# Run-length attention: the PE transposes issued as plain f32 matmuls by the identity

## The chip, the cores and the metric

The kernel runs on one core of a Trainium2 chip, as one program. The metric is device time in microseconds: the median of the runs of a kernel, compared with the median of the other kernel's. Matrix work runs on TensorE (PE), vector work on VectorE (DVE), activations on ScalarE (ACT), the rest on GpSimd (POOL); SyncE (SP) issues transfers.

## What is computed

The reference is a chain of six residual layers on x of shape 16 x 128 x 16 x 16, all f32: a memory lookup, a shifted convolution, run-length attention, a mixture of 16 experts, causal attention and a mixture of 8 experts. The change lies in the third, run-length attention, on 16 images of T = 256 tokens and 8 heads of 16 channels:

```python
iq = softmax((x @ wq).reshape(B, T, H, Hd) / tau)   # ik, iv likewise, tau = 0.1
a = einsum('bthd,bshd->bhts', iq, ik)
a = rosa_scan(a)             # y[r,c] = x[r,c] * (y[r-1,c-1] + 1), lower triangle
a = softmax((a + c / (r + 1)) / tau, causal)
o = einsum('bhts,bshd->bhtd', a, iv)
o = einsum('bhtd,hde->bhte', o, wo.reshape(H, Hd, Hd))
```

## The kernel before

`rosa_attention` (from line 889) holds scores with the key position s on the partitions: four tiles `held`, each 128 partitions x 64 query rows x 128 pairs of image and head. The recurrence runs along a diagonal, from row r-1 to row r, so it wants the pairs on the partitions and s along the free axis. So each query row is turned, scanned, normalised in part and turned back.

The 256 query rows go in 64 groups of 4 (`GROUP`), in quarters q = 0 to 3 of 16 groups (`PER_Q`). A row has one chunk of 128 key positions in quarters 0 and 1, and two in quarters 2 and 3 (`chunks`). `lines` is a second view of the same four tiles in which the four rows of a group are the innermost axis; an operand `lines[...][:, g, :, i]` therefore has its elements 4 floats apart, while `held[...][:, row, :]` is contiguous. The weighing at line 1111 reads `lines`, and quarter 3's scores are written in that order, since its tiles are those of quarters 0 and 1 used again.

What happens with group g:

- PE, `turn_rows(g)` (line 1061): 4 or 8 transposes of 128 x 128 f32 into PSUM `ps_row` (line 1070), once the scans of group g-2 are done.
- DVE: four scans (line 1229), each waiting for the one before, and the maximum (`top`, line 1236), queued behind the first scan of group g+1.
- POOL: `centre` (line 1323) subtracts the maximum; ACT: `exp` (line 1195).
- PE, `turn_back(g)` (line 1073), two groups later: 4 transposes for each chunk from `z` into `ps_back` (line 1085), once the buffer of two chunks earlier has been read.
- ACT (line 1180) and DVE (line 1247), in turns, copy a chunk back into `lines` times a factor.

PE's order is written out in a loop over g (line 1131): `turn_rows(g + 1)`, `weigh` for two images in eight groups of each later quarter (line 1111, 32 or 64 small matmuls), a first `score` job (line 1053, matmuls on strips of 32 rows that compute scores of later quarters), `turn_back(g - 2)`, `turn_sums` (line 1124, already a plain matmul by the identity), and a second `score` job. Before the loop PE does the first quarter's scores and `turn_rows(0)`. All other engines run loops of their own in the same order of groups; semaphores join them. `keep.ident` is the 128 x 128 f32 identity.

Of the kernel before, what the change touches and what calls it, by code (L numbers as in the profile page):

```python
# [14 lines left out]
P = 128  # L15
# [860 lines left out]
ZR = 3  # L876
# [12 lines left out]
def rosa_attention(nc, top, q_dram, keep):  # L889
# [5 lines left out]
    with ExitStack() as ctx:  # L895
# [6 lines left out]
        z = s.sb("a_z", [P, ZR, GROUP, T])  # L902
# [10 lines left out]
        ps_row = [s.ps(f"a_ps_row{i}", [P, 2, 512]) for i in range(2)]  # L913
        ps_back = [s.ps(f"a_ps_back{i}", [P, 512]) for i in range(2)]
# [85 lines left out]
        def items_before(q):  # L1000

            return sum(len(sets) for _, g, _, sets in jobs if g < PER_Q * q)
# [14 lines left out]
        def before(no):  # L1017

            return (no + 1) // 2, no // 2
# [17 lines left out]
        def _(pe):  # L1037
# [23 lines left out]
            def turn_rows(g):  # L1061
                q = g // PER_Q
                pe.wait_ge(score_held, items_before(q))
                if g >= 2:
                    pe.wait_ge(scanned, GROUP * (g - 1))
                for i in range(GROUP):
                    for k in range(chunks[q]):
                        at = (i * chunks[q] + k) * P
                        row = lines[place[q][k]][:, g % PER_Q, :, i] if q == 3 else held[place[q][k]][:, GROUP * g % QUARTER + i, :]
                        last = pe.transpose(ps_row[g % 2][:, at // 512, at % 512:at % 512 + P], row, keep.ident[:])  # L1070
                last.then_inc(row_turned, 1)

            def turn_back(g):
                q = g // PER_Q
                pe.wait_ge(exped, g + 1)
                for k in range(chunks[q]):
                    no = back_no[g, k]
                    if no >= 2:
                        a, d = before(no - 1)
                        if no % 2 == 0:  # L1080
                            pe.wait_ge(back_act, a)
                        else:
                            pe.wait_ge(back_dve, d)
                    for i in range(GROUP):
                        last = pe.transpose(ps_back[no % 2][:, i * P:(i + 1) * P],  # L1085
                                            z[:, g % ZR, i, k * P:(k + 1) * P], keep.ident[:])
                    last.then_inc(back_turned, 1)

            def weigh(q, m):
# [38 lines left out]
            for no in jobs_at(-1):  # L1128
                score(no)
            turn_rows(0)  # L1130
            for g in range(NGROUP):
                beside = jobs_at(g)
                if g + 1 < NGROUP:
                    turn_rows(g + 1)
                for q, m in sums_at(g):
                    weigh(q, m)
                for no in beside[:1]:
                    score(no)
                if g >= TURN:
                    turn_back(g - TURN)  # L1140
                for q, m in sums_at(g):
                    turn_sums(q, m)
                for no in beside[1:]:
                    score(no)
            for g in range(NGROUP - TURN, NGROUP):
                turn_back(g)
# [1983 lines left out]
```

## Time and profile before

| what | us |
|---|---|
| three runs | 1306.39, 1293.37, 1306.94 |
| median | 1306.39 |
| the profiled execution | 1306.87 |
| its span in the trace | 1304.9 |
| PE busy in the span (matmul records) | 1074.1 |
| line 1070, 384 matmul records | 64.1 |
| line 1085, 384 matmul records | 65.4 |

The span runs from the first to the last instruction of the profiled execution. PE has two kinds of records: a load of the stationary operand (PEld), and the matmul itself (PE). Records of neighbouring matmuls overlap, so that the distance between starts, not the duration, tells the rate. In a row of the timeline, "x8" is eight instructions merged, with the time from the first start to the last end.

### The profile page before, as it was taken

The numbers are of one execution on the slowest core, as the hardware profiler recorded it, in microseconds if no ns is written. First come the engines' busy times: TensorE is split into PE (matmuls) and PEld (weight loads), VectorE is DVE, ScalarE is ACT, GpSimd is POOL, SyncE is SP. The second block draws the span as 40 slices with busy tenths as digits, with TensorE's granted clock in tenths as the row PEclk, the third lists the DMA queues.
The fourth block names the chain that finished last, engine by engine and source line by source line (L and its number), as shares of the span: only waits on it lengthen the run. The fifth ranks groups of instructions, "written<-read, shape, count | busy, mean of one in ns | idle before, by whom it ended". The sixth has DMA issues, their size and how long they took to land. (4 is left out here: it accounts for less than half of the span.)

```text
span 1304.9 us, 31087 instructions
## 1 busy us (share of the span) xinstructions
PE 1074.1 (82%) x9968; PEld 906.5 (69%) x9968; DVE 803.6 (62%) x2717; ACT 662.5 (51%) x1439; POOL 563.5 (43%) x776
## 2 busy tenths in 40 slices
PE   4529787699989786787999999938899997889992
PEld 3429654588767675555999999925566665789991
DVE  6864498233577874576555555556665655578875
ACT  3522376345655653534566666514565653456651
POOL 3700144111343452114677677421236666676660
PEclk9859899557999997789999999958999997689995
DMA  2120001100000000650111111033200000232217
GB/s 81 54 48 7 7 17 48 28 14 13 16 8 10 2 2 2 257 208 13 41 50 46 46 48 46 31 105 111 69 2 22 22 24 28 66 90 71 70 47 200
DMA packets 68762, 67.65 MB, mean 52 GB/s; under 512 B 22864, under 2 KB 61392, under 8 KB 67360
## 3 DMA queue, kind: packets, MB, share of 16 engines
q1 hardware_dynamic: 58240, 44.74, 11.2%
q0 software_dynamic: 10400, 21.35, 5.2%
q8 instruction: 68, 1.11, 0.4%
q14 instruction: 54, 0.44, 0.1%
HBM read 44.65 MB, written 21.93 MB: 51 GB/s over the span
## 5 line engine op out<-in xcount | busy, mean ns | idle before, releaser
L1323 POOL TENSOR_TENSOR a_z<-a_y,a_peak 128x16 f32<-128x16 f32 (+31 forms) x64 | 67.6, 1057 | 146.8 <-DVE a_peak L1236 117.7
L1485 ACT ACTIVATE m_w_up<-m_up 128x512 f32 x150 | 94.5, 630 | 48.8 <-PE c_ps_e L1465 38.1
L2560 DVE TENSOR_REDUCE c_peak<-c_ps_s 128x2 f32<-128x256 f32 (+1 forms) x128 | 65.5, 554 | 82.0 <-PE c_ps_s L2884 81.5
L1229 DVE SCALAR_TENSOR_TENSOR a_y<-a_y,a_ps_row 128x1 f32<-128x1 f32 (+51 forms) x256 | 72.5, 283 | 59.2 <-PE a_ps_row L1070 52.4
L1488 ACT ACTIVATE m_w_down<-m_down 128x512 f32 x150 | 93.1, 621 | 18.2 <-PE c_ps_o L1475 10.1
L2377 POOL TENSOR_SCALAR_AFFINE_SELECT c_e<-c_e 128x256 f32<-128x256 f32 x128 | 49.1, 408 | 118.0 <-ACT c_e L2464 117.9
L1516 POOL DMA_INDIRECT m_xn<-xn_scratch,m_source x79 | 77.4, 980 | 49.2 <-PE m_ps_r L1455 21.1
L1521 POOL DMA_INDIRECT ys_scratch<-m_xn,m_target x79 | 77.8, 985 | 38.4 <-issue 20.9
L1085 PE MATMUL a_ps_back<-ident,a_z 128*128 128x128 f32 x384 | 65.4, 315 | 29.5 <-ACT a_held L1180 29.3
L2464 ACT ACTIVATE c_e<-c_ps_e 128x768 f32<-128x768 f32 x64 | 51.9, 811 | 74.0 <-PE c_ps_e L2909 73.9
L1536 ACT ACTIVATE m_xn<-m_ps_g 128x512 f32<-128x512 f32 x79 | 47.2, 597 | 78.8 <-PE m_ps_u L1465 77.6
L1601 POOL DMA_INDIRECT ys_scratch<-c_e,relu_xin x71 | 69.3, 977 | 40.7 <-issue 36.0
L1465 PE MATMUL m_ps_g<-m_ext,m_w_up 128*128 128x128 f32 x632 | 84.3, 277 | 0.8 <-DVE m_w_up L1551 0.8
L1465 PE MATMUL m_ps_u<-m_ext,m_w_up 128*128 128x128 f32 x632 | 84.3, 277 | 0.0
L1465 PE MATMUL c_ps_e<-m_ext,m_w_up 128*128 128x128 f32 x568 | 80.3, 287 | 2.0 <-DVE relu_ht L1636 1.9
L1636 DVE TENSOR_SCALAR relu_ht<-c_ps_e,relu_bias 128x128 f32<-128x128 f32 x284 | 79.3, 342 | 0.1
L1465 PEld LDWEIGHTS m_ps_g<-m_ext,m_w_up 128*128 128x128 f32 x632 | 77.5, 193 | 0.9 <-issue 0.9
L1465 PEld LDWEIGHTS m_ps_u<-m_ext,m_w_up 128*128 128x128 f32 x632 | 77.8, 194 | 0.0
L1085 PEld LDWEIGHTS a_ps_back<-ident,a_z 128*128 128x128 f32 x384 | 48.3, 159 | 39.8 <-issue 37.3
L1465 PEld LDWEIGHTS c_ps_e<-m_ext,m_w_up 128*128 128x128 f32 x568 | 73.6, 202 | 3.2 <-issue 2.9
L2396 POOL DMA_INDIRECT xs_scratch<-n_xn,m_slot x64 | 63.1, 986 | 20.4 <-issue 15.8
L1070 PE MATMUL a_ps_row<-ident,a_held 128*128 128x128 f32 x384 | 64.1, 310 | 2.0 <-ACT a_held L1169 1.2
(449 smaller groups left out, 3002.5 us busy)
## 6 DMA issues: line engine op xcount, KB each, us to landing
relu_xin<-xs_scratch SPq DMA_DIRECT2D x71, 64.5 KB, 1.8
m_up<-in_m_gate SPq DMA_DIRECT2D x2, 2048.0 KB, 16.1
m_up<-in_m_up SPq DMA_DIRECT2D x2, 2048.0 KB, 20.4
m_down<-in_m_down SPq DMA_DIRECT2D x2, 2048.0 KB, 25.3
m_y<-ys_scratch SPq DMA_DIRECT2D x16, 256.0 KB, 5.1
a_qx<-q_scratch SPq DMA_DIRECT2D x160, 16.0 KB, 1.7
c_rows<-ys_scratch SPq DMA_DIRECT2D x10, 256.0 KB, 3.4
xc<-in_x SPq DMA_DIRECT2D x4, 512.0 KB, 5.7
```

The costliest lines, as they stand in the source:

```text
L1070: last = pe.transpose(ps_row[g % 2][:, at // 512, at % 512:at % 512 + P], row, keep.ident[:])
L1085: last = pe.transpose(ps_back[no % 2][:, i * P:(i + 1) * P], z[:, g % ZR, i, k * P:(k + 1) * P], keep.ident[:])
L1229: dve.scalar_tensor_tensor(y[:, r % (YR * GROUP), 1:r + 2], y[:, (r - 1) % (YR * GROUP), 0:r + 1], 1.0, ps_row[g % 2][:, at // 512, at % 5 ...
L1323: pool.tensor_tensor(z[:, g % ZR, :, 0:wide], y[:, at:at + GROUP, 1:wide + 1], peak[:, g % 2, :, None].to_broadcast([P, GROUP, wide]), ALU ...
L1465: last = pe.matmul(ps[u % 2][:, k * P:(k + 1) * P], w[:, u % 2, k * P:(k + 1) * P], xt[:, u % 2, :], start=True, stop=True)
L1485: act.activation(w_up[0][:, u % 2, :], m.up[0][:, e, :], ACT.Copy).then_inc(self.placed[0], 1)
L1488: act.activation(w_down[:, u % 4], m.down[:, e], ACT.Copy).then_inc(self.down_placed, 1)
L1516: pool.indirect_dma_start(xin[:, j % XR, :], None, xs_dram, bass.IndirectOffsetOnAxis(m.source[:, j:j + 1].bitcast(U32), 0)).then_inc(load ...
L1521: pool.indirect_dma_start(ys_dram, bass.IndirectOffsetOnAxis(m.target[:, j:j + 1].bitcast(U32), 0), yout[:, j % XR, :], None).then_inc(sto ...
L1601: pool.indirect_dma_start(ys_dram, bass.IndirectOffsetOnAxis(xin[:, u, C:C + 1].bitcast(U32), 0), yout[:, u, :], None).then_inc(stored[u], 16)
L1636: dve.tensor_scalar(ht[:, u % 2, k, :], ps_up[0][u % 2][:, k * P:(k + 1) * P], bias[:, u % XR, k:k + 1], 0.0, ALU.add, ALU.max).then_inc(h ...
L2560: dve.tensor_reduce(peak[:, b % 2, tile, half, pair[0]:pair[1] + 1, HD], ps_s[:, :, 0:P] if tile == 0 else ps_s[:, :, P:SPAN], AX.X, ALU.m ...
```

## The change

Both kinds of transposes in `rosa_attention` become matmuls with the same two operands, the data as the stationary one and the identity as the moving one, each started and stopped by itself. Waits, buffers, order and everything else stay as they are. 768 instructions are touched: 384 at line 1070 and 384 at line 1085.

```diff
@@ turn_rows(g)
                     for k in range(chunks[q]):
                         at = (i * chunks[q] + k) * P
                         row = lines[place[q][k]][:, g % PER_Q, :, i] if q == 3 else held[place[q][k]][:, GROUP * g % QUARTER + i, :]
-                        last = pe.transpose(ps_row[g % 2][:, at // 512, at % 512:at % 512 + P], row, keep.ident[:])
+                        last = pe.matmul(ps_row[g % 2][:, at // 512, at % 512:at % 512 + P], row, keep.ident[:], start=True, stop=True)
                 last.then_inc(row_turned, 1)
@@ turn_back(g)
                     for i in range(GROUP):
-                        last = pe.transpose(ps_back[no % 2][:, i * P:(i + 1) * P],
-                                            z[:, g % ZR, i, k * P:(k + 1) * P], keep.ident[:])
+                        last = pe.matmul(ps_back[no % 2][:, i * P:(i + 1) * P],
+                                            z[:, g % ZR, i, k * P:(k + 1) * P], keep.ident[:], start=True, stop=True)
                     last.then_inc(back_turned, 1)
```

## Rows read from the trace of the kernel before

**Rows 1.** The page: the span, and each engine's busy time, share and instructions.

```profile
span 1304.9 us, 31087 instructions
PE 1074.1 (82%) x9968; PEld 906.5 (69%) x9968; DVE 803.6 (62%) x2717; ACT 662.5 (51%) x1439; POOL 563.5 (43%) x776
```

**Rows 2.** Table of windows: stretches of groups 4-12, 28-35, 39-41, 48-51, 52-59.

```profile
core 0: us, PE busy (x) PEld busy (x) DVE busy (x) ACT busy (x) POOL busy (x), PEclk, DMA share, GB/s
264.11:299.27 35.16, 35.16 (x217) 30.16 (x217) 10.55 (x49) 17.16 (x48) 3.62 (x9) 0.50 0.07 16
...
357.66:374.85 17.19, 13.07 (x118) 11.01 (x118) 14.95 (x44) 11.20 (x28) 7.84 (x8) 1.00 0.07 15
389.83:407.28 17.45, 17.45 (x218) 14.94 (x217) 10.84 (x31) 9.51 (x24) 5.96 (x7) 1.00 0.04 9
430.38:444.54 14.16, 8.12 (x67) 7.47 (x66) 11.59 (x24) 7.98 (x21) 6.04 (x4) 1.00 0.01 1
444.54:480.31 35.77, 34.01 (x706) 29.31 (x704) 27.44 (x61) 19.27 (x48) 17.96 (x15) 1.00 0.01 3
```

**Rows 3.** Groups by form (busy us, mean ns); timeline (start us, us) at full clock.

```profile
L1465 PE MATMUL m_ps_u<-m_ext,m_w_up 128*128 128x128 f32 x632 | 84.3, 277 | 0.0
...
404.15 1.09 PE L1085 MATMUL a_ps_back<-ident,a_z 128*128 128x128 f32 x8
...
703.00 1.06 PE L1475 MATMUL m_ps_y<-m_w_down,m_xn 128*128 128x128 f32 x8
```

**Rows 4.** Timeline of PE at half clock, in the attention and once later.

```profile
302.27 1.11 PE L1085 MATMUL a_ps_back<-ident,a_z 128*128 128x128 f32 x4
303.18 1.06 PE L1070 MATMUL a_ps_row<-ident,a_held 128*128 128x128 f32 x4
304.17 0.58 PE L1053 MATMUL a_ps_score<-a_qx,k_t 32*128 32x128 f32 x1
...
304.55 0.42 PE L1053 MATMUL a_ps_score<-a_qx,k_t 32*128 32x128 f32 x1
...
888.59 0.63 PE L2807 MATMUL c_ps_x<-c_wv,c_xt 128*128 128x128 f32 x2
```

**Rows 5.** Weight loads: a plain group's mean; line 1070 (min/median/max) in quarters 2, 3.

```profile
L1465 PEld LDWEIGHTS m_ps_u<-m_ext,m_w_up 128*128 128x128 f32 x632 | 77.8, 194 | 0.0
...
L1070 PEld LDWEIGHTS a_ps_row<-ident,a_held x88: 137/141/143, 380.4 to 427.2; 128*128 128x128 f32 x88
...
L1070 PEld LDWEIGHTS a_ps_row<-ident,a_held x123: 195/209/230, 430.9 to 492.8; 128*128 128x128 f32 x123
```

**Rows 6.** Quarter 3: line 1070's matmul records, and the timeline of all engines.

```profile
L1070 PE MATMUL a_ps_row<-ident,a_held x125: 273/283/421, 430.8 to 492.9; 128*128 128x128 f32 x125
...
437.41 1.12 PE L1070 MATMUL a_ps_row<-ident,a_held 128*128 128x128 f32 x8
...
438.85 0.98 DVE L1236 TENSOR_REDUCE a_peak<-a_y 128x4 f32<-128x800 f32 x1
...
439.91 1.52 POOL L1323 TENSOR_TENSOR a_z<-a_y,a_peak 128x800 f32<-128x800 f32 x1 [2.57 <-DVE a_peak L1236]
...
441.47 0.87 ACT L1195 ACTIVATE a_z<-a_z 128x800 f32<-128x800 f32 x1 [2.08 <-POOL a_z L1323]
...
442.24 1.25 ACT L1180 ACTIVATE a_held<-a_ps_back,a_factor 128x128 f32<-128x128 f32 x4
...
443.64 1.06 PE L1085 MATMUL a_ps_back<-ident,a_z 128*128 128x128 f32 x8 [2.08 <-ACT a_held L1180]
```

**Rows 7.** Table of windows at half clock; the timeline of PE in the second.

```profile
309.70:313.10 3.40, 3.28 (x19) 2.65 (x16) 0.62 (x3) 2.53 (x7) 0.00 (x0) 0.50 0.11 26
487.20:490.60 3.40, 2.94 (x14) 2.97 (x15) 1.59 (x4) 2.04 (x7) 1.65 (x1) 0.50 0.00 0
...
487.66 1.94 PE L1085 MATMUL a_ps_back<-ident,a_z 128*128 128x128 f32 x8 [2.50 <-ACT a_held L1180]
489.39 1.63 PE L1070 MATMUL a_ps_row<-ident,a_held 128*128 128x128 f32 x8
```

## The prediction

> **What bounds the kernel now.** I first read the page for its size: a span of 1304.9 us with PE (the matmul record) busy 1074.1 us of it [rows 1]. The change touches one stage only, the run-length attention, so I next read its stretches in the table of windows, cut at starts of turn_rows [rows 2]. The reader is to see that PE's part differs from piece to piece. From 264 to 299 us (nine groups of 3.91 us each) PE is busy 35.16 of 35.16 us, and its granted clock is 0.50, that is 1.2 GHz. From 358 to 375 us (eight groups of 2.15 us) it is busy 13.07 of 17.19 and from 390 to 407 us (three groups of 5.8 us) all of 17.45, both at 2.4 GHz. Of the last quarter (16 groups) the first four groups (430 to 445 us) have PE at 8.12 of 14.16: there a loop of waits through all engines sets the pace. The next eight (445 to 480 us) are nearly full again, 34.01 of 35.77. So an instruction that gets longer on PE costs nearly its whole amount in most of the stage, and its part in a loop in the rest.
>
> Then I read single instructions. Line 1070 and line 1085 are issued 384 times each (the code: 16 groups x 4 rows x 1, 1, 2 and 2 chunks). What one costs PE is not its duration but the distance between starts, as neighbours overlap.
>
> **The rate of a stream.** Eight plain f32 matmuls of 128x128 by 128 at the full clock take 1.06 us from first start to last end, one of them 277 ns: (1.06 - 0.277)/7 = 0.112 us apart [rows 3]. Eight transposes at line 1085 take 1.09 us, with a late first one; without that lateness they would be 0.109 apart (computed from the trace's starts, and (1.09 - 0.055 - 0.273)/7 agrees; 0.273 is one of them and 0.055 the lateness) [rows 3]. At half clock, four transposes take 1.06 us with 0.42 each, so 0.213 apart, and two plain ones take 0.63, so 0.21 apart [rows 4]. A plain matmul therefore streams at the rate of a transpose: +0.003 us at full clock, 0 at half.
>
> **The load of the weights.** Here the two kinds differ: a transpose's load record has 141 ns, a plain one's 194 [rows 5]. In a stream this hides under the matmul before it. It shows at the head of a block, where the load can't run ahead: after a wait, or after matmuls on another strip of the array. At half clock four transposes with such a head take 1.11 us against 1.06 without: +0.05 [rows 4]. A plain head there takes 0.58 against 0.42: +0.16 [rows 4]. At full clock the transposes' head is +0.055 [rows 3], the plain one's I take as +0.10, half of which is the 53 ns between the load records. So each head costs +0.11 more at half clock and +0.05 at full clock.
>
> **The strided rows of the last quarter.** For q = 3, line 1069 takes its row from `lines`, whose elements lie 4 floats apart. Its load record has a median of 209 ns there, against 141 in the quarter before [rows 5], and eight matmuls take 1.12 us, (1.12 - 0.283)/7 = 0.120 apart [rows 6]. The load has become longer than the matmul and sets the distance. This operand appears in no plain matmul before, so I bound it. Below: if the plain load reads each element once, it stays at 0.120 apart, +0. Above: the transpose's load grows by 68 ns with the stride; a plain load of contiguous data already takes 53 ns more than a transpose's, about as if 128 columns were loaded twice. If both loads pay the stride, two times 0.120 = 0.240 apart, +0.120 each. A middle value (one pays) is +0.06. I take +0.120: the two loads' difference of 53 ns is nearest to "once more the same". 16 groups x 8 = 128 such rows give up to 15.4 us on PE.
>
> **The sum.** (1) Groups 2 to 15 at half clock, PE full: one head each at turn_back, 14 x 0.108 = 1.5 us, and two of turn_rows, 0.2: +1.7. (2) The other 47 groups at full clock: about 1.5 heads x 0.05 and 4 to 16 streamed instructions x 0.003, so 0.1 a group, 4.7 in all, of which I put three quarters on the path, between PE's shares of 57% (8.12 of 14.16) and 100% in [rows 2]: +3.5. (3) Strided rows: in the eight groups where PE is full but for some 0.2 us a group, 8 x (0.96 - 0.2) = +6.1. In the eight others the loop is this: turn_rows 1.12, a scan 0.4, top 0.98, centre 1.52, exp 0.87, ACT's back 1.25, turn_back about 0.9, then turn_rows again [rows 6]. That is 7.0 us, and two groups take 7.1 (14.16/2 [rows 2]), so every second turn_rows lies in it: 8/2 x 0.96 = +3.8, and the head and streaming of its turn_back and turn_rows make it 4.1. Together 1.7 + 3.5 + 6.1 + 4.1 = +15.4 us.
>
> Nothing is removed: scans, exps, copies, scores, waits, semaphore counts and DMAs stay, and PSUM gets f32 as before. The products by 1 and 0 summed in f32 keep the output's form. The profiled execution took 1306.87 us (a span of 1304.9 and 2.0 around it), 0.5 above the median 1306.39. 1306.4 + 15.4 = 1321.8; I say 1322.
>
> Where cover goes: in the loop groups turn_rows of the other parity, now 2.0 us instead of 1.1, still fits in PE's 6.0 us idle of 14.16 [rows 2]. If it does not, the loop pays all 8 x 0.96 and the sum is 3.6 us higher.
>
> **Rivals.**
> (A) Strided plain loads are cheap (+0 to +0.06 each). For it: the plain stream already moves at 0.112, hardly under 0.120, so a read once per element would hide. Against it: the 53 ns. Time 1306.4 + 5.2 = 1312, up to 1317. Chance 0.35.
>
> (B) The clock rises earlier, the other way about. PE is full at 1.2 GHz [rows 2], about half of it with transposes: two blocks of four, 8 x 0.213 = 1.7 of 3.9 us. In the trace this lasts from the first turn_rows at 252 us to 313 us. If plain matmuls raise the clock where these transposes did not, a group falls from 3.91 to about 2.2 us (ACT, 17.16 us in nine groups [rows 2], would then be the bound at 1.9, and the light groups at full clock take 2.15 [rows 2]). 13 groups x 1.7 = 22 us saved, and the 1.7 us of cold heads too. With (3) dear: 1306.4 - 22 + 13.7 = 1298; with it cheap 1288. It decides as soon as the clock is up by about 285 us: 8 groups x 1.7 = 13.6, the whole of the other costs. Against it: from 487.2 to 490.6 us PE issued fourteen matmuls at half clock, all of them transposes of lines 1085 and 1070 (the last two of the second row start later), and the clock was full behind it [rows 7]. Before 313 us it is much the same: from 309.7 us on, PE is busy 3.28 of 3.40 us, in the timeline with hardly anything but these two lines [rows 7]; the groups ahead of that mix in scores on 32 rows. So transposes raise the clock here, and scores seem to be what does not. The Trainium skill (TensorE: Matmul & The Clock Gate, section PE-mode transpose) says that transpose mode does not count as PE being busy in the same way; by that rule (B) would be what happens, and the stretch at 487 us disagrees. Chance 0.12.
>
> (C) A plain f32 matmul costs four times a transpose. It would add 3 x 0.109 x 768 = 251 us of PE time, some 1540 us in all. The plain stream at 0.112 apart speaks against it. The same page (section Terms) calls transpose mode 4x faster for FP32; the rows here, 0.112 and 0.109, do not show it. Chance 0.01. That the two calls emit the same instructions, so that nothing changes (1306), is ruled out nearly by the 53 ns between the loads: 0.01.
>
> (D) The forecast, strided loads dear: 0.51, its own range 1315 to 1330.
>
> **How the numbers follow.** About 1% (13 us) is what a measurement can tell from no change, since the three runs before lie 13.6 us apart (1293.37 to 1306.94). Slower by over 1% needs 1319.5: most of (D) and (C), 0.47. Faster by over 1% needs under 1293.3: (B) with cheap strided loads, and a little of the scatter, 0.07. The rest, 0.46, lies within. Low end: (A) at 1312 less half the scatter, 1304. High end: all costs on the path, 1306.4 + 1.7 + 4.7 + 15.4 = 1328, and a few us of half clock more where loads thin out the matmuls, 1332.
>
> **What would show it.** Line 1085's load at 192 to 194 ns instead of 141, starts 0.112 apart; line 1070's load in the last quarter near 330 ns and starts 0.24 apart (step 3), or 209 and 0.12 (A). Groups of 3.91 us at half clock becoming 4.02. The window from 444.5 us on longer by 0.76 a group. For (B): clock 1.00 well before 313 us. The forecast is wrong if the strided load is not dear, if the clock's rise moves by several groups, or if the other parity's turn_rows enters the loop.

## The result and the profile after

The changed kernel takes 1365.99 us (median of 4 runs, 1365.0 to 1368.5) against 1306.66 us before (4 runs, 1293.4 to 1314.0). By these medians it takes 1.045 times as long; with the longest of the four runs before (1314.0) left out, the ratio of the means is 1.049, with a 95% interval of 1.041 to 1.057. The forecast was 1322 us with a range of 1304 to 1332. So the sign was right, and the size was off by a factor of almost four: +59 us instead of +15.

The kernel before has short and long executions: in a later session of 23, three took 1285 to 1286 us (mean granted clock 0.90 to 0.91) and twenty 1304 to 1318 us (0.88 to 0.89), and its profile here (1306.87 us, 0.885) is of the longer kind.

The page of the changed kernel, first the span and the engines, then the two groups of the change (busy us, mean ns; idle before):

```profile
span 1364.3 us, 32623 instructions
PE 1160.4 (85%) x10736; PEld 1005.1 (74%) x10736; DVE 805.5 (59%) x2717; ACT 664.7 (49%) x1439; POOL 563.6 (41%) x776
...
L1070 PE MATMUL a_ps_row<-ident,a_held 128*128 128x128 f32 x768 | 131.8, 322 | 1.2 <-ACT a_held L1169 1.2
L1070 PEld LDWEIGHTS a_ps_row<-ident,a_held 128*128 128x128 f32 x768 | 123.2, 240 | 6.2 <-issue 3.4
...
L1085 PE MATMUL a_ps_back<-ident,a_z 128*128 128x128 f32 x768 | 103.6, 286 | 4.8 <-ACT a_held L1180 4.7
```

The counts answer most of the question. Each line is still reached 384 times, but each has 768 matmul records and 768 loads, and PE has 10736 records where it had 9968 [rows 1]: 768 more. A plain f32 matmul is issued as two pairs of a load and a matmul; a transpose is one pair. DVE, ACT and POOL do the same work as before.

The table of windows, for the same groups as in [rows 2] (4 to 12, 28 to 35, 39 to 41, 48 to 51, 52 to 59), here cut at the groups' first scans:

```profile
core 0: us, PE busy (x) PEld busy (x) DVE busy (x) ACT busy (x) POOL busy (x), PEclk, DMA share, GB/s
263.95:291.60 27.65, 27.65 (x290) 25.48 (x291) 11.25 (x51) 16.55 (x45) 3.62 (x9) 1.00 0.08 18
355.19:377.18 21.99, 21.99 (x216) 21.51 (x216) 16.23 (x45) 11.15 (x28) 8.48 (x9) 1.00 0.04 10
396.14:419.33 23.19, 23.19 (x272) 20.95 (x274) 10.84 (x30) 10.10 (x26) 5.94 (x6) 1.00 0.04 9
451.96:474.02 22.06, 22.06 (x136) 21.94 (x138) 11.40 (x24) 8.07 (x20) 6.04 (x4) 1.00 0.00 1
474.02:537.70 63.68, 63.68 (x834) 59.77 (x835) 28.98 (x64) 19.87 (x48) 19.15 (x16) 1.00 0.01 2
```

Two things are to be seen. PE is now full in every stretch, also in groups 48 to 51 (22.06 of 22.06 us, before 8.12 of 14.16), where a loop of waits set the pace. And the first line is shorter than before, 27.65 us against 35.16 for nine groups, because the granted clock is 1.00 where it was 0.50.

The time by quarters makes the account. It is worked out from the starts of the scans at line 1229 (first scans of groups 0, 16, 32, 48 and 63), in us. The cuts lie at scans, so turn_rows of group 48, the first on strided rows, still counts to quarter 2. The last four columns belong to experiments below ("strided kept": all plain but quarter 3's turn_rows):

| quarter | before | changed | turn_back plain | turn_rows plain | all twice | strided kept |
|---|---|---|---|---|---|---|
| 0 | 59.2 | 46.6 | 47.2 | 49.8 | 45.3 | 46.8 |
| 1 | 55.0 | 64.4 | 60.0 | 58.2 | 62.8 | 64.4 |
| 2 | 64.1 | 86.4 | 73.6 | 74.1 | 82.7 | 83.6 |
| 3, to group 63 | 63.1 | 102.8 | 70.2 | 91.6 | 81.2 | 70.3 |
| span | 1304.9 | 1364.3 | 1315.7 | 1336.6 | 1336.4 | 1335.5 |

The changed kernel's quarters differ by -12.6, +9.4, +22.3 and +39.7 us, 58.8 in sum; the first scan comes 1.3 us later, and all behind group 63 is 0.8 us shorter. That is the whole 59.4 us of the span.

### The profile page after: what moved, and what is told of

Read it like the earlier page. It is cut to its first block and busy times, and to the rows that moved or that the text cites. A ratio compares the mean times of both kernels' runs of the same rounds, so it can differ in the third digit from the quotient of the medians.

```text
span 1364.3 us, 32623 instructions
## 1 busy us (share of the span) xinstructions
PE 1160.4 (85%) x10736; PEld 1005.1 (74%) x10736; DVE 805.5 (59%) x2717; ACT 664.7 (49%) x1439; POOL 563.6 (41%) x776
## 5 line engine op out<-in xcount | busy, mean ns | idle before, releaser
L1070 PE MATMUL a_ps_row<-ident,a_held 128*128 128x128 f32 x768 | 131.8, 322 | 1.2 <-ACT a_held L1169 1.2
L1070 PEld LDWEIGHTS a_ps_row<-ident,a_held 128*128 128x128 f32 x768 | 123.2, 240 | 6.2 <-issue 3.4
L1085 PE MATMUL a_ps_back<-ident,a_z 128*128 128x128 f32 x768 | 103.6, 286 | 4.8 <-ACT a_held L1180 4.7
L1085 PEld LDWEIGHTS a_ps_back<-ident,a_z 128*128 128x128 f32 x768 | 93.2, 196 | 10.7 <-issue 5.7
L1536 ACT ACTIVATE m_xn<-m_ps_g 128x512 f32<-128x512 f32 x79 | 47.2, 597 | 79.0 <-PE m_ps_u L1465 78.9
```

Source lines behind the costliest of these rows:

```text
L1070: last = pe.matmul(ps_row[g % 2][:, at // 512, at % 512:at % 512 + P], row, keep.ident[:], start=True, stop=True)
L1085: last = pe.matmul(ps_back[no % 2][:, i * P:(i + 1) * P], z[:, g % ZR, i, k * P:(k + 1) * P], keep.ident[:], start=True, stop=True)
```

## The experiments

**One kind at a time.** The first changes only line 1085, the second only line 1070.

```diff
-                        last = pe.transpose(ps_back[no % 2][:, i * P:(i + 1) * P],
-                                            z[:, g % ZR, i, k * P:(k + 1) * P], keep.ident[:])
+                        last = pe.matmul(ps_back[no % 2][:, i * P:(i + 1) * P],
+                                            z[:, g % ZR, i, k * P:(k + 1) * P], keep.ident[:], start=True, stop=True)
```

> Only turn_back's 384 transposes are plain matmuls, turn_rows keeps its transposes. Theory P (two passes): each plain f32 matmul is issued as two pairs of load and matmul 0.112 us apart, 0.223 us instead of 0.109 for a transpose; then line 1085 has 768 records and line 1070 384. With the clock rising near 255 us as in the changed kernel the first quarter gets 12 us shorter, the second 5, the third 10 and the last 11 us longer: about 1320 us. If the clock rises only where both kinds are plain, the first quarter is 13 us longer instead: about 1346 us.

```diff
-                        last = pe.transpose(ps_row[g % 2][:, at // 512, at % 512:at % 512 + P], row, keep.ident[:])
+                        last = pe.matmul(ps_row[g % 2][:, at // 512, at % 512:at % 512 + P], row, keep.ident[:], start=True, stop=True)
```

> Only turn_rows is plain. Theory P with a strided plain load that pays twice in each of its two passes (0.466 us a row in the last quarter against 0.120): last quarter some 30 us longer, second 5, third 11, first 12 shorter if the clock rises early: about 1342 us. If the strided rows are not what costs (rival: all plain matmuls cost alike), the last quarter grows by only 11 us and the time is about 1320 us, the same as with turn_back alone.

Measured: 1317.46 us and 1338.18 us (two runs each, within 0.7 us). Both first quarters are short (47.2 and 49.8 us): with one kind alone the clock also rose ahead of the 313 us of the kernel before, but later than in the changed kernel, at 271.5 and 275.8 us against 255.4. In quarters 1 to 3 turn_back costs 5.0 + 9.5 + 7.2 = 21.7 us, turn_rows 3.2 + 10.0 + 28.5 = 41.7. Both together cost 71.4, 8 us more than the sum. A likely reason is that each alone still finds idle time of PE to hide in: in quarter 3 PE is busy 62.4 of 70.0 us with turn_back plain and 102.5 of 102.8 with both. The last quarter singles out turn_rows.

**The strided rows.** The changed kernel, but with quarter 3's rows as transposes:

```diff
+                        if q == 3:
+                            last = pe.transpose(ps_row[g % 2][:, at // 512, at % 512:at % 512 + P], row, keep.ident[:])
+                        else:
+                            last = pe.matmul(ps_row[g % 2][:, at // 512, at % 512:at % 512 + P], row, keep.ident[:], start=True, stop=True)
```

> All as in the changed kernel, but the last quarter's turn_rows, whose operand has its elements 4 floats apart, keeps its 128 transposes. Theory: the strided plain rows cost 0.466 us against 0.120, 2.8 us a group of PE time, 44 us in 16 groups, of which about 29 on the path: about 1337 us. Rival: they cost no more than other plain rows (0.223 against 0.120, 13 us of PE time): about 1357 us.

Measured: 1335.37 us (two runs, 1333.3 and 1337.5). The last quarter falls from 102.8 to 70.3 us. Quarter 2 falls as well, by 2.8 us, which is what the eight rows of group 48 in it cost more (8 x 0.347, from the distances below). So the 128 instructions hold 35.3 us. The span falls by less, 28.8 us, as the part behind group 63 came out 6 us longer in this execution, in code that is the same. The records of line 1070 in the changed kernel, in quarters 2 and 3 (min/median/max ns), show why; below them its timeline of PE in quarter 3 (start us, us):

```profile
L1070 PEld LDWEIGHTS a_ps_row<-ident,a_held x126: 186/192/192, 380.7 to 429.9; 128*128 128x128 f32 x126
...
L1070 PEld LDWEIGHTS a_ps_row<-ident,a_held x176: 308/329/332, 454.8 to 534.8; 128*128 128x128 f32 x176
...
474.95 2.05 PE L1085 MATMUL a_ps_back<-ident,a_z 128*128 128x128 f32 x16
...
477.95 4.00 PE L1070 MATMUL a_ps_row<-ident,a_held 128*128 128x128 f32 x16
```

A strided load takes 329 ns against 192 for a contiguous one, and sixteen records take 4.00 us against 2.05 for the sixteen contiguous ones of a turn_back. The records are (4.00 - 0.397 - 0.10)/15 = 0.233 us apart (0.397 is one record, 0.10 the late head), and a call has two: 0.467 us. The transpose of the same operand took 0.120 [rows 6]. On contiguous data it is 2 x 0.112 = 0.223 against 0.109.

**Transposes issued twice.** To tell the number of passes from the kind of instruction, every transpose is issued twice in a row into the same place:

```diff
-                        last = pe.transpose(ps_row[...], row, keep.ident[:])
+                        for _ in range(2):
+                            last = pe.transpose(ps_row[...], row, keep.ident[:])
...
-                        last = pe.transpose(ps_back[...], z[...], keep.ident[:])
+                        for _ in range(2):
+                            last = pe.transpose(ps_back[...], z[...], keep.ident[:])
```

> Every transpose is issued twice, as a transpose, into the same place; no plain matmul is added. It tells the count of passes from their kind. Theory S (the clock rises because more of PE's time is work on all 128 rows, of either kind): clock full from about 255 us on, first quarter about 46 us, and the whole like the changed kernel but for the strided rows, which cost 0.24 us a row instead of 0.466: about 1342 us. Theory K (transposes do not count for the clock, plain matmuls do): half clock until about 313 us or later, groups of 5.3 to 5.6 us in the first quarter, about 1380 us.

Measured: 1338.79 us (two runs). Quarters 0 to 2 come out within 4 us of the changed kernel's, and the last one is 81.2 us instead of 102.8; on strided rows two transposes take 2 x 0.120 us of PE and a plain call 0.467. The clock is the second finding. Windows and timeline of this kernel at its first turn_rows (lines are one later here):

```profile
251.40:254.80 3.40, 2.84 (x14) 2.85 (x15) 0.63 (x4) 0.50 (x2) 0.00 (x0) 0.50 0.16 34
254.80:258.20 3.40, 3.40 (x48) 2.95 (x49) 0.89 (x8) 1.80 (x4) 0.22 (x1) 1.00 0.09 19
...
251.96 3.32 PE L1071 MATMUL a_ps_row<-ident,a_held 128*128 128x128 f32 x16 [1.17 <-ACT a_held L1171]
```

and of the changed kernel:

```profile
251.90:255.30 3.40, 2.84 (x13) 2.84 (x14) 0.62 (x4) 0.51 (x2) 0.00 (x0) 0.50 0.14 30
255.30:258.70 3.40, 3.40 (x47) 3.04 (x46) 0.69 (x6) 1.66 (x4) 0.21 (x1) 0.98 0.10 22
...
252.46 3.46 PE L1070 MATMUL a_ps_row<-ident,a_held 128*128 128x128 f32 x16 [1.17 <-ACT a_held L1169]
```

Both have sixteen records on all 128 rows back to back, one with transposes and one with plain matmuls, and in both the clock goes from 1.2 to 2.4 GHz within them (at 254.8 and 255.4 us). Theory K is out: the clock can rise on transposes alone. Before, turn_rows(0) and turn_rows(1) were only eight records, followed by scores on 32 rows, and the clock stayed.

But the block is not enough every time. With turn_rows alone plain, the same sixteen records start at 252.76 us, and the clock stays at half for 20 us more, with PE full:

```profile
252.00:255.40 3.40, 2.64 (x12) 2.64 (x13) 0.45 (x3) 0.71 (x2) 0.00 (x0) 0.50 0.16 33
255.40:258.80 3.40, 3.40 (x34) 3.18 (x34) 0.86 (x7) 0.21 (x1) 0.22 (x1) 0.50 0.05 10
```

So more work on all 128 rows makes the early clock likely; what decides it in one execution is not shown.

**The changed kernel from transposes alone.** As above, with quarter 3's turn_rows four times:

```diff
+                        for _ in range(4 if q == 3 else 2):
+                            last = pe.transpose(ps_row[...], row, keep.ident[:])
```

> The changed kernel's cost rebuilt from transposes alone: every transpose issued twice, and those of the last quarter's turn_rows (elements 4 floats apart) four times. If a plain f32 matmul is worth two transposes of PE time on contiguous data and four on strided data (0.466 against 4 x 0.120), and the clock does not care for the kind, all four quarters take what they take in the changed kernel within 3 us each: the last one 103 us against 81 us with all issued twice, the whole about 1363 us. If the strided cost sits elsewhere (in waits or in the scans behind turn_rows), the last quarter ends well off 103 us.

Measured: 1364.15 us (two runs, 1358.2 and 1370.1). Quarters 1, 2 and 3 took 62.8, 84.6 and 103.3 us, against 64.4, 86.4 and 102.8: PE time equal to that of the plain calls, made of transposes, gives the same quarters. That it is four transposes and not two on strided rows was put in from the measured distances: a plain call has two records there too, each as long as two transposes, and why its load pays so much more for the stride is not shown. Quarter 0 missed: 54.7 us in the profiled run, against 46.6. The clock there came up only at 275.5 us, though turn_rows of groups 0 and 1 is the same code as in the kernel with all issued twice. When it rises differs between executions.

**The clock alone.** In the changed kernel a loss and a gain are mixed. The next kernels leave all as before and only issue a few transposes twice (or plain) at the start, to get the clock without the cost.

```diff
 # turn_rows; the first kernel does the same in turn_back; the second has g < 2, in turn_rows only
-                        last = pe.transpose(ps_row[...], row, keep.ident[:])
+                        for _ in range(2 if g < 4 else 1):
+                            last = pe.transpose(ps_row[...], row, keep.ident[:])
```

> The kernel before, in which only the transposes of the first four groups (g < 4, both kinds) are issued twice: 36 more transposes by themselves. Theory S: the clock rises at about 255 us as with all of them twice and then stays up with single transposes, groups of the first quarter take 2.0 to 2.3 us instead of 3.91, that quarter 36 to 40 us instead of 59.2: about 1284 us in its profiled run, faster than the kernel before. It also gives the first quarter at full clock with transposes, against which the changed kernel's 46.6 us are to be read. Rival: single transposes do not hold the clock, it falls again within a few groups, 1300 us.

> Only turn_rows of groups 0 and 1 is issued twice, 8 more transposes. If the first dense stretch of work on all 128 rows is enough, the clock rises at 255 us and all is as with four groups, 1284 us. If it is not enough, half clock until about 313 us and 1306 us, as before.

```diff
 # likewise in turn_back
+                        if g < 4:
+                            last = pe.matmul(ps_row[...], row, keep.ident[:], start=True, stop=True)
+                        else:
+                            last = pe.transpose(ps_row[...], row, keep.ident[:])
```

> As the kernel with the first four groups issued twice, but there as plain matmuls instead (each two passes), transposes from group 4 on. Theory S: the kind does not matter, the clock rises at about 255 us and the time is the same within 3 us: 1284. Theory K (only plain matmuls count) was that transposes alone would not do it, then only this one of the two is fast.

Measured: 1288.62 us (5 runs), 1286.45 (4 runs, 1282.5 to 1290.6) and 1288.67 (4 runs, 1287.6 to 1290.8). The kernel before took 1308.26 us in that session (7 runs, one of them short, 1285.3). The first kernel has 32 more transposes (10000 matmul records against 9968), not 36. Kind and number hardly matter; eight more transposes do as well. But the rival was right in part: single transposes do not always hold the clock. In the profiled run of the first of them (1305.88 us, the one long run of its five) the clock fell from 281 us on, and again later; the windows:

```profile
257.00:281.00 24.00, 22.71 (x267) 19.73 (x265) 9.72 (x53) 16.61 (x45) 3.37 (x10) 1.00 0.11 23
281.00:304.80 23.80, 23.68 (x140) 20.17 (x140) 9.06 (x36) 11.94 (x31) 3.30 (x6) 0.50 0.07 14
```

These are 267 matmuls in 24 us at the full clock and 140 in as long a time at half. PE was nearly full in both stretches; what made the clock fall is not shown.

**Warming PE ahead of the scores** was meant to beat them:

```diff
+            def warm(n):
+                for _ in range(n):
+                    pe.transpose(ps_back[0][:, 0:P], keep.k_t[:, 0:P], keep.ident[:])
+
+            warm(24)
             for no in jobs_at(-1):
                 score(no)
+                warm(4)
             turn_rows(0)
```

> The kernel before with 24 transposes of keys into a buffer that nobody reads before the first score job, and 4 behind each of the eight jobs (56 in all). Theory S: they raise the clock while PE would wait for the first transfer, and keep it up through the scores on 32 rows, so that group 0 starts 3 us earlier and the first quarter runs at full clock, about 36 us: 1281 us. If the 4 behind each job are too few, the clock falls in the scores and the time is 1306 us plus 3.

It missed: 1304.31 us (4 runs: 1293.2, 1294.6, 1314.1 and 1317.7). Timeline and windows of the shortest:

```profile
229.16 4.23 PE L1130 MATMUL a_ps_back<-ident,k_t 128*128 128x128 f32 x24 [2.59 <-PEq L695]
236.10 0.58 PE L1053 MATMUL a_ps_score<-a_qx,k_t 32*128 32x128 f32 x1 [2.72 <-DMA a_qx<-q_scratch]
...
232.10:235.50 3.40, 1.28 (x12) 1.04 (x10) 3.37 (x2) 0.00 (x0) 1.98 (x1) 1.00 0.14 32
235.50:262.80 27.30, 26.58 (x170) 21.74 (x172) 1.71 (x8) 9.30 (x18) 0.00 (x0) 0.50 0.11 23
```

The 24 transposes raise the clock, then PE waits 2.72 us for a transfer and the clock is back at half for all the scores. The 32 others then run at half clock in the way of the scores, and group 0's first scan comes at 261.9 us instead of 253.3. The first quarter itself took 36.3 us. Here such work in front of a wait and among the scores put off the first scan by 8.6 us; right in front of dense work, with turn_rows of groups 0 and 1 issued twice, it came at 254.8 us, 1.5 later than before.

**The two last** ask whether more can be had, and time the best one again. The first adds groups 15 to 20:

```diff
+                        for _ in range(2 if g < 2 or 15 <= g <= 20 else 1):
+                            last = pe.transpose(ps_row[...], row, keep.ident[:])
```

> turn_rows issued twice in groups 0 and 1 and in 15 to 20, where the clock of the kernel with only groups 0 and 1 fell again for 10 us. If this keeps it up, the second quarter goes from 58.9 to 55 us: about 1283 us. If the clock there hangs on something else, 1287 and 1 us of extra transposes.

> The same kernel as the one with turn_rows of groups 0 and 1 issued twice, timed in five rounds for a surer comparison with the kernel before: 1283 to 1291 us, against 1285 to 1314 of the kernel before, whose clock rises early in some executions and at 313 us in others.

Measured: 1287.55 us (10 runs, 8 of them from 1282 to 1291 and two at 1309 and 1311) and 1290.07 us (12 runs, 11 of them from 1283 to 1295, one at 1319), against 1309.63 us of the kernel before in 23 runs. The first is no better than the second within this scatter, and the second quarter, which it was meant to shorten, took 55.7 us in its profile and 54.6 in that of the second, without the additions. Against the four shortest runs of the kernel before (1284.9 to 1303.8), the second without its one long run is 0.9995 times as long (0.9937 to 1.0053). So it hardly makes a run shorter than the kernel's best (1282.5 against 1284.9); what the medians show is that it is short in 11 of 12 runs instead of 3 of 23. Over all sessions it stayed under 1296 us in 15 of 16 runs, and the kernel before in 7 of 37. How often the kernel before is short differs between sessions (two of three in that of the first experiments). The gain is the clock: windows from its fall to its rise, and then for the first quarter, in the profiled run of the second (span 1281.4 us):

```profile
227.70:255.00 27.30, 15.52 (x143) 14.34 (x144) 7.70 (x10) 9.06 (x18) 4.89 (x5) 0.50 0.13 29
...
254.30:289.40 35.10, 32.94 (x376) 28.19 (x376) 16.98 (x84) 26.93 (x74) 6.04 (x15) 0.99 0.11 24
```

and the same quarter of the kernel before, in a long execution:

```profile
253.30:312.50 59.20, 59.08 (x374) 50.34 (x374) 17.88 (x86) 28.08 (x75) 6.03 (x15) 0.50 0.07 15
```

374 matmuls then took 59.2 us and 376 now take 35.1.

## Why the prediction was wrong, step by step

**The rate of a stream: this step failed.** It took the distance between two records, 0.112 us, for the cost of one plain matmul of the program. The distance is right and is the same in the changed kernel; the cost of a call is two of them, 0.223 us. The sign was in the rows: line 1465 has 632 records for one PSUM tile [rows 3], and the code reaches it 79 times with four chunks each, 316 calls. `turn_sums`, a plain matmul by the identity in the same stage, shows it too: its four calls at 405.18 us are one row of the timeline of the kernel before, with eight records:

```profile
405.18 1.09 PE L1124 MATMUL a_ps_o<-ident,a_os 128*64 128x128 f32 x8
```

The prediction counted calls of the changed lines (384 records, 384 calls) but never those of the plain rows that it took as its price. So +0.003 us a call should have been +0.114. For 640 calls on contiguous data that is 73 us of PE time, priced at under 2. The signs that the prediction named for single records mostly came out (a load of 192 ns, starts 0.112 us apart, a strided load of 329 ns with starts 0.233 apart) and could not have shown the error: it lay in the number of records.

**The load of the weights.** The heads cost what was said at full clock: at line 1085 the second record starts 0.213 us after the first instead of 0.112, so +0.10. They were a detail.

**The strided rows.** The upper bound of +0.120 was too low. The mechanism in it, that each load of a plain matmul pays the stride and that a plain call loads twice what a transpose does, pointed the right way, and the size was off: the measured 0.467 against 0.120 is +0.347 us a row. Each of the two records alone takes 0.233, about the 0.240 that I gave to the whole call: the same two passes were missed once more. 128 x 0.347 = 44 us of PE time, of which 35.3 us lie on the path.

**The share on the path.** In all, 73 + 44 = 117 us of PE time were added by this working; PE's busy time in the changed kernel is 113.9 us above that of the last kernel measured above (turn_rows of groups 0 and 1 issued twice; 1160.4 against 1046.5), whose clock is nearly the same. At nearly equal clock they cost 11.1 us in quarter 0 (46.6 against the 35.5 of that kernel), and 9.4, 22.3 and 39.7 in the others, against the kernel before: 82.5 us, 70%. In quarter 3 each group got 3.7 us more of PE work (8 x 0.347 + 8 x 0.114). Groups 48 to 51 grew by 7.9 of 14.8 us and groups 52 to 59 by 27.4 of 29.5, first scan to first scan. So the prediction's weighing, half in the loop groups and nearly all where PE is full, came out. But it said that the other parity's turn_rows would fit in PE's idle time, and with such amounts the loop groups became full of PE too.

**Rival (B), the earlier clock, came about**, though not for the reason that would have made it one. In the changed kernel's profile the clock was full from 255 us on instead of 313, and its four runs all have a mean clock of 0.914 to 0.917. The early clock gave back 59.2 - 35.5 = 23.7 us, close to the 22 worked out for it. The forecast gave it 0.12, because transposes were seen to raise the clock and plain matmuls were thought to be no more work. The first half was right. The Trainium skill (TensorE: Matmul & The Clock Gate, section PE-mode transpose) says that the full clock does not engage for transposes, as these do not count as PE being busy in the same way; the kernel with every transpose issued twice, without a plain matmul added, disagrees, its clock being full from 254.8 us on. So the kind of the instruction is not needed for the early clock, and the amount of work on all 128 rows goes with it, if not in every execution.

**Rival (C), four times a transpose**, was turned down by the same misreading, and came about on the strided rows. On contiguous data the factor is 0.223/0.109 = 2.0; on strided data it is 0.467/0.120 = 3.9. The Trainium skill (TensorE: Matmul & The Clock Gate, section Terms) calls transpose mode 4x faster for FP32; the measured factors agree for the strided operand alone.

**The sum**: 82.5 of cost at full clock, less 23.7 for the clock, gives +58.8 us; the forecast had +15.4. The clock's gain hid more than a quarter of the loss. The sign came out right, but not by this sum: the clock alone gave back more (23.7 us) than the whole cost that the forecast counted (15.4).

## What to carry to other kernels

Before a record of a trace is used as a price, divide the number of records by the number of calls in the code: a plain f32 matmul was two pairs of load and matmul here, a transpose one. Keep `transpose` for turning f32 data on PE, above all if the turned operand is strided (a factor of 3.9 here). A stage that is full of PE at half clock may be put right by a few more matmuls on all 128 rows in one block at its start: eight did it here in 15 of 16 runs. Look at the scatter of its times first, as the kernel may be short by itself in some.

## What was not expected of the hardware

- A strided stationary operand (elements 4 floats apart) makes a plain load take 329 ns instead of 192, a transpose's 209 instead of 141; the records then come 0.233 and 0.120 us apart, against 0.112 and 0.109.
- PE's records were busy for 26.58 of 27.30 us at a clock of 0.50 in the kernel with warming, mostly with matmuls on strips of 32 rows. What in that stretch kept the clock low was not tried.
- The same kernel can take 1285 or 1309 us. No short execution of the kernel before was profiled; its mean clock (0.90 to 0.91 against 0.88 to 0.89) and the profiles of kernels that differ from it by eight transposes point to the moment at which the clock rises in this stage.
